# One mega-kernel reordered: shared expert between the convolutions, both expert passes as one pipeline of 80 chunks after four attention steps, FFN chunks ahead of the last norms

### What is the reference?

```python
xn = layernorm(x)                                    # no gain, no bias
# branch 1
h = conv1d_grouped(gelu(conv1d_grouped(xn)))         # width 128 -> 512 -> 128, 5 taps
h = layernorm(h + xn) * g0 + b0
for l in range(4):                                   # linear attention, 16 heads of 8
    q = gelu(h @ Wq + bq) + 0.21; k = gelu(h @ Wk + bk) + 0.21; v = h @ Wv + bv
    z = 1 / (q . mean_over_tokens(k) + 1e-6)         # per head and token
    kv = rope(k)^T v / n                             # per head, 8 x 8
    h = layernorm(rope(q) @ kv * z + h) * gA + bA
a = layernorm(gelu(h @ W1 + b1) @ W2 + b2 + h) * g2 + b2n
# branch 2: 64 experts of inner width 64, top 6 of 4 chosen groups, and a shared expert of 128
shared = (silu(xn @ sg.T) * (xn @ su.T)) @ sd.T
routed = sum over the 6 chosen experts e of w_e * (silu(xn @ eg_e.T) * (xn @ eu_e.T)) @ ed_e.T
out = x + a + shared + routed
```

### What was edited?

1. The shared expert runs on TensorE, VectorE and ScalarE between conv batches 1 and 2, ahead of the routing of part 1. Its buffers move out of the routing region (activations to `tmp`, weights to the end of `u`), its weights are loaded at the start, and its down projection alternates between two banks.
2. The norms of conv batches 2 and 3 are applied inside the attention loop, one per step, as later steps do it.
3. Attention steps 0 to 3 come first, then both expert passes as one pipeline of 80 chunks, then steps 4 to 15. The loads of the last chunks of pass 0 run on into pass 1, once the scatters of part 1 are done.
4. At the end the first FFN chunks go ahead of the last two attention norms, and VectorE no longer waits for the last normalised attention output before it handles the first FFN chunk.

```diff
-PHASES = (0, 3, 4, STEPS)
+EXPERTS_AT = 4
+DOWN_BANKS = (4, 7)
...
-        swg, swu, swd, shs0, shs1, shh0, shh1 = carve(u, [P, P, P] + [HALF] * 4)
+        swg, swu, swd = carve(u[:, 9 * N + BT * (H + 2) + H:], [P] * 3)
+        shs0, shs1, shh0, shh1 = carve(tmp, [HALF] * 4)
...
# SyncE
-            for p in range(PARTS):
+            def load_tile_experts(p):
...
+            load_tile_experts(0)
+            sp.wait_ge(shg_ps, XCHUNKS)
+            sp.dma_start(xn_fm[:, :], a["rope"]).then_inc(tables_in, 16)
...
+            load_tile_experts(1)
...
+            scatters_done(0)
+            sp.wait_ge(kvden_ps, EXPERTS_AT)
+            for r in range(RB + STORE_LAG):
+                load_rows(0, r // RB, r % RB)
             for p in range(PARTS):
                 i0 = p * LOOPS
...
                 for j in range(CHUNKS - 2 * RB, CHUNKS):
-                    if j + RB + STORE_LAG < CHUNKS:
-                        load_rows(p, i0 + (j + RB + STORE_LAG) // RB, (j + STORE_LAG) % RB)
+                    k = j + RB + STORE_LAG
+                    if k == CHUNKS and p + 1 < PARTS:
+                        scatters_done(p + 1)
+                    if k < CHUNKS or p + 1 < PARTS:
+                        load_rows(p + k // CHUNKS, i0 + k // RB, k % RB)
                     store_rows(p, i0 + j // RB, j % RB)
...
# VectorE
             route(0)
-            conv_norms(0)
+            dve.wait_ge(bias_added, 1)
+            conv_copy(0)
+            conv_copy(1)
+            shared_gated(0)
+            conv_stats(0)
+            shared_gated(1)
+            shared_sum(0)
+            conv_stats(1)
+            shared_gated(2)
+            shared_sum(1)
+            conv_scale()
+            for j in range(3, XCHUNKS):
+                shared_gated(j)
+                shared_sum(j - 1)
+            shared_sum(XCHUNKS - 1)
             route(1)
+            for b in (2, 3):
+                conv_copy(b)
+                conv_stats(b)
+            conv_scale()
             dve.wait_ge(te_out, 16 * PARTS)
...
-            for p in range(PARTS):
-                for b in range(2):
-                    dve.memset(hT[b][I:P, :], 0.0)
-                dve.drain()
-                pipeline(dve, p, [(1, keep_weights), (0, gated), (-1, even_columns), (-2, expert_rows)])
-                for r in range(RB):
-                    dve.wait_ge(rows_out[r], 16 * LOOPS * (p + 1))
-                attention(*PHASES[p + 1:p + 3])
+            for b in range(2):
+                dve.memset(hT[b][I:P, :], 0.0)
+            dve.drain()
+            pipeline(dve, [(1, keep_weights), (0, gated), (-1, even_columns), (-2, expert_rows)])
+            for r in range(RB):
+                dve.wait_ge(rows_out[r], 16 * PARTS * LOOPS)
+            attention(EXPERTS_AT, STEPS)
...
-            dve.wait_ge(xh_ready, B + STEPS)
...
# ScalarE
             for b in range(B):
+                if b == 2:
+                    act.wait_ge(de_out, 16 * B)
+                    for j in range(XCHUNKS):
+                        shared_silu(j)
+                if b == 3:
+                    normalized(0)
                 for g in range(CG):
                     conv_gelu(b, g)
...
-                    if n >= 3 and n > n0:
-                        normalized(B + n - 3)
-                        feature_major(B + n - 3, (0,))
+                    if n and n > n0:
+                        normalized(n + 1)
+                        feature_major(n + 1, (0,))
...
# TensorE
+            def shared():
+
+                pe.wait_ge(shared_in, 48)
+                pe.wait_ge(c1_done, 2 * CG)
+                shared_up(0)
+                shared_up(1)
+                for j in range(XCHUNKS):
+                    shared_down(j)
+                    if j + 2 < XCHUNKS:
+                        shared_up(j + 2)
+
             for b in range(B):
+                if b == 2:
+                    conv_turn(1)
+                    shared()
                 pe.wait_ge(x6_in[b % 2], 16 * NX6 * (b // 2 + 1))
...
             back(1)
+            conv_turn(3)
+            pe.wait_ge(back_done, 4)
...
                 ffn_up(0)
                 ffn_up(1)
-                back(B + STEPS - 2)
                 ffn_down(0)
                 ffn_up(2)
+                back(B + STEPS - 2)
                 ffn_down(1)
                 ffn_up(3)
                 back(B + STEPS - 1)
...
-            pipeline(pe, p, [(1, rows_T), (0, gate_up), (-1, gated_T), (-2, down)])
-                attention(n, PHASES[p + 2])
+            pipeline(pe, [(1, rows_T), (0, gate_up), (-1, gated_T), (-2, down)])
+            attention(EXPERTS_AT, STEPS)
```

More of the change, by code:

```diff
@@ L321, in is_first, with pipeline @@
             return isinstance(i, int) and i == 0 and s < 2
-        def pipeline(eng, part, stages):
-            base = part * LOOPS
+        def pipeline(eng, stages):
+            loops, chunks = PARTS * LOOPS, PARTS * CHUNKS
             def step(i, r):
@@ L329, in step @@
                     o = r + off
-                    if isinstance(i, int) and not 0 <= RB * i + o < CHUNKS:
+                    if isinstance(i, int) and not 0 <= RB * i + o < chunks:
                         continue
-                    stage(base + i + o // RB if isinstance(i, int) else i + o // RB, o % RB)
+                    stage(i + o // RB, o % RB)
             for s in range(-1, RB):
                 step(s // RB, s % RB)
-            with eng.Fori(base + 1, base + LOOPS - 1) as i:
+            with eng.Fori(1, loops - 1) as i:
                 for r in range(RB):
                     step(i, r)
-            for s in range((LOOPS - 1) * RB, CHUNKS + 2):
+            for s in range((loops - 1) * RB, chunks + 2):
                 step(s // RB, s % RB)
@@ L357, in _ @@
             sp.dma_start(ln2b_b[:, :], a["ln2_b"].rearrange("(a f) -> a f", a=1).broadcast_to([P, H])).then_inc(param_in, 16)
+            sp.dma_start(swg, a["sg"]).then_inc(shared_in, 16)
+            sp.dma_start(swu, a["su"]).then_inc(shared_in, 16)
+            sp.dma_start(swd, a["sd"]).then_inc(shared_in, 16)
             def store_pairs(b):
@@ L428, in store_rows, with scatters_done @@
                 sp.dma_start(ys_v[p][bass.ds((i - p * LOOPS) * RB + r, 1)], yo[r]).then_inc(rows_out[r], 16)
+            def scatters_done(p):
+                for g in range(p * GROUPS // PARTS, (p + 1) * GROUPS // PARTS):
+                    sp.wait_ge(scattered[g], 16 * TG8 * K)
+            scatters_done(0)
+            sp.wait_ge(kvden_ps, EXPERTS_AT)
+            for r in range(RB + STORE_LAG):
+                load_rows(0, r // RB, r % RB)
             for p in range(PARTS):
                 i0 = p * LOOPS
[L432 to L436, removed]
                 with sp.Fori(i0, i0 + LOOPS - 2) as i:
@@ L701, in pair_scale, with conv_copy, conv_stats, conv_scale @@
                 dve.drain().then_inc(stats_ready, 2)
[L703 to L715, removed]
-                    dve.drain()
-                    for t in range(BT):
-                        dve.bn_stats(stats[:, b % 2 * BT + t, :], o[:, t, :])
+            def conv_copy(b):
+                o = xo2[b % 2]
+                if b >= 2:
+                    dve.wait_ge(xh_ready, b - 1)
+                for hf in range(2):
+                    dve.wait_ge(res_ps, 2 * b + hf + 1)
+                    for q in range(2):
+                        ins = dve.tensor_copy(
+                            o[:, 4 * hf + 2 * q:4 * hf + 2 * q + 2, :].rearrange("p a (g c) -> p a g c", c=CW),
+                            bank[TURN_BANKS[b % 2][hf]][:, q * 2 * H:(q + 1) * 2 * H].rearrange("p (g a c) -> p a g c", a=2, c=CW))
+                    ins.then_inc(res_read, 1)
+                dve.drain()
+            def conv_stats(b):
+                if b >= 2:
+                    dve.wait_ge(xh_ready, 2)
+                for t in range(BT):
+                    dve.bn_stats(stats[:, b % 2 * BT + t, :], xo2[b % 2][:, t, :])
+            def conv_scale():
                 scale_of(2 * BT, EPS_LN, rstd2)
@@ L813, in shared_sum @@
                 dst = x_tm[:, j * CT:(j + 1) * CT, :].rearrange("p t f -> p (t f)")
-                dve.tensor_tensor(dst, dst, bank[4][:, :], ALU.add).then_inc(shd_read, 1)
+                dve.tensor_tensor(dst, dst, bank[DOWN_BANKS[j % 2]][:, :], ALU.add).then_inc(shd_read, 1)
             route(0)
-            conv_norms(0)
+            dve.wait_ge(bias_added, 1)
[13 more added lines that the diff above has]
+            shared_sum(XCHUNKS - 1)
             route(1)
+            for b in (2, 3):
+                conv_copy(b)
+                conv_stats(b)
+            conv_scale()
             dve.wait_ge(te_out, 16 * PARTS)
[L820 to L831, removed]
             dve.wait_ge(attn_in, 32)
@@ L834, in _ @@
             dve.drain().then_inc(shift_ready, 1)
-            attention(*PHASES[0:2])
+            attention(0, EXPERTS_AT)
             def gated(i, r):
@@ L891, in _ @@
```

(101 more changed lines are left out.)

7 lines of the change are left out of this document (1 added, 6 removed).

### What does the profiler show before the change?

One profiled execution on the slowest core, in us unless ns is written; L12 is line 12 of the kernel. 1 busy time (PEld: TensorE's weight loads), 2 busy tenths in 40 slices (PEclk: granted clock), 3 DMA queues, 4 the chain that ended last, 5 costly groups with the idle time before them and its releaser, 6 DMA issues.

```text
span 781.6 us, 15653 instructions
## 1 busy us (share of the span) xinstructions
PE 655.9 (84%) x4568; PEld 521.4 (67%) x4569; DVE 514.8 (66%) x1808; ACT 367.9 (47%) x751; POOL 494.8 (63%) x417
## 2 busy tenths in 40 slices
PE   1786594586996999996799999799999999969992
PEld 1722232254775999995699997588777887737672
DVE  6997499443376666663566665378777787731887
ACT  1643235126224655543555555265566655565430
POOL 1221787777777777706888888887888888860000
PEclk9999796788898999998999999899999999988996
DMA  9999995419613888842599996221222232220002
GB/s 318 164 187 330 191 394 216 146 51 400 233 50 104 257 266 266 268 162 72 132 236 251 251 252 163 36 35 52 34 36 36 35 37 35 35 30 1 1 28 81
DMA packets 71772, 114.73 MB, mean 147 GB/s; under 512 B 10658, under 2 KB 42660, under 8 KB 68772
## 3 DMA queue, kind: packets, MB, share of 16 engines
q1 hardware_dynamic: 41508, 88.76, 37.5%
q0 software_dynamic: 30208, 25.29, 17.5%
HBM read 55.02 MB, written 58.98 MB: 146 GB/s over the span
## 4 chain that ended last, share of the span: by engine, by line
PE 60%; DVE 17%; DMA 8%; ACT 6%; issue 4%; DVEq 3%; SPq 2%; ACTq 0%
PE bank L1454 9%; PE bank L1435 9%; PE bank L1264 8%; PE bank L1247 5%; PE bank L1427 4%; PE bank L1316 4%; DMA x_pairs<-arena 4%; PE bank L1317 4%; DMA arena<-x_pairs 3%; PE bank L1443 2%; PE bank L1161 2%; ACT u L976 2%; PE bank L1302 2%; PE bank L1151 2%; ACT u L919 1%
## 5 line engine op out<-in xcount | busy, mean ns | idle before, releaser
L493 POOL DMA_INDIRECT xn_r<-rows_out,addr x192 | 285.7, 1488 | 81.8 <-issue 58.2
L479 POOL DMA_INDIRECT rows_in<-xn_r,addr x192 | 190.7, 993 | 58.2 <-issue 51.2
L1435 PE MATMUL bank<-arena,u 128*128 x640 | 85.0, 276 | 0.7 <-ACT u L1087 0.7
L1454 PE MATMUL bank<-arena,u 128*128 x640 | 85.5, 278 | 0.0
L1454 PEld LDWEIGHTS bank<-arena,u 128*128 128x128 f32 x640 | 78.6, 194 | 0.5 <-issue 0.4
L1264 PE MATMUL bank<-u 128*128 128x130 f32 x512 | 68.0, 297 | 12.9 <-DVE u L756 12.9
L1435 PEld LDWEIGHTS bank<-arena,u 128*128 128x128 f32 x640 | 78.0, 192 | 1.2 <-issue 1.2
L1264 PEld LDWEIGHTS bank<-u 128*128 128x128 f32 x512 | 66.1, 211 | 13.7 <-DVE u L756 13.6
L1087 ACT ACTIVATE u<-bank 128x512 f32<-128x512 f32 x80 | 47.5, 597 | 57.9 <-PE bank L1427 57.8
L845 DVE TENSOR_TENSOR u<-u,bank 128x256 f32<-128x256 f32 x80 | 33.7, 421 | 58.1 <-ACT u L1095 58.1
L1247 PE MATMUL bank<-h_fm,w 128*128 128x512 f32 x128 | 62.7, 614 | 2.8 <-ACT u L976 2.7
(11 more groups left out here) (175 smaller groups left out, 1265.1 us busy)
## 6 DMA issues: line engine op xcount, KB each, us to landing
rows_in<-arena SPq DMA_DIRECT2D x20, 1032.0 KB, 16.5
u<-rows_in SPq DMA_DIRECT2D x80, 258.0 KB, 3.7
rows_out<-u SPq DMA_DIRECT2D x80, 256.0 KB
arena<-in_wgu SPq DMA_DIRECT2D x1, 4096.0 KB, 19.1
arena<-in_wed SPq DMA_DIRECT2D x1, 4096.0 KB, 29.9
arena<-x_pairs SPq DMA_DIRECT2D x16, 255.5 KB, 13.2
rows_in<-xn_r,addr POOLq DMA_INDIRECT x192, 6.5
xn_r<-rows_out,addr POOLq DMA_INDIRECT x192, 3.3
```

Of the source, the lines that this page charges most:

```text
L479: pool.indirect_dma_start(xs[p][:, :], bass.IndirectOffsetOnAxis(addr[:, q:q + 1].bitcast(U32), 0), xn_w[:, t, :], None).then_inc(scattere ...
L493: pool.indirect_dma_start(routed[:, t, :], None, ys[p][:, :], bass.IndirectOffsetOnAxis(addr[:, q:q + 1].bitcast(U32), 0), compute_op=ALU. ...
L1435: ins = pe.matmul(bank[2 + b][:, t * P:(t + 1) * P], xT[b][:, t * P:(t + 1) * P], wgu_sb[:, bass.ds(expert(r, t), 1), :].rearrange("p a v ...
L1454: ins = pe.matmul(bank[6 + b][:, t * P:(t + 1) * P], hT[b][:, t * P:(t + 1) * P], wed_sb[:, bass.ds(expert(r, t), 1), :].rearrange("p a v ...
```

### How long did it take before?

| | us |
|---|---|
| median of three runs | 779.81 |
| profiled execution, its own time | 783.73 |
| its span in the profile | 781.6 |
| TensorE matmul busy | 655.9 (84%) |
| VectorE busy | 514.8 (66%) |
| ScalarE busy | 367.9 (47%) |
| GpSimd busy | 494.8 (63%) |

### Did it help?

The edit saved 5.6% of the run time.

The kernel after takes 736.12 us (median of four runs, 735.81 to 736.39), against 780.92 us for the kernel before in the same session. The ratio is 0.9439, 95% interval 0.9405 to 0.9473: 44.8 us less. The forecast was 728 us, range 713 to 744.

The account below looks back on a forecast made before the run. TensorE's one fixed order was taken as the bound, held by routing, attention pipeline fills and the last norms. Savings of 28, 18, 3 and 6 us sum to 55, from 779.8 to 725; plus 3 for collisions gives 728 us, range 713 to 744.

Parts of the forecast that it names:

- The shared expert: Front of the kernel: run earlier, in TensorE's 12.5 us conv wait, it starts attention near 161 instead of 189: minus 28 us.
- The lone attention step: Attention step between the expert passes: 34 us alone, 16 us in a running pipeline; merged into the first group saves 18 us.
- The expert pipeline: Both expert passes: one fill and drain of the pipeline goes, saving 3 us.
- The tail: End of the kernel: TensorE's 4.4 us and VectorE's 24.6 us waits go partly; TensorE stays the limit, saving 6 us.
- GpSimd, the risk that was named: Scatters and gathers around the passes: stores before pass 1 may stall a little; gathers end near 686, ahead of FFN chunks.
- The slower outcome that the forecast priced at 785 us: VectorE's part 1 routing and the scatters slip, pass 1 stalls, late gathers hold the end; slower by over 1%: chance 0.01.
- The allowance of 3 us for collisions: Whole kernel: 3 us added to the summed 725 us for what collides, giving 728.

### Why was the prediction right, and which term was mis-sized?

**The outcome and its cause.** The kernel got 44.8 us faster (780.9 to 736.1, ratio 0.944) because TensorE, which works through one fixed order, waits less and runs faster behind the waits that went. In the two profiles, whose spans differ by 47.0 us, its idle time fell by 32.2 us (125.7 to 93.5). Its busy time fell by 14.8 us (655.9 to 641.1) for the same 4568 matmuls, as its mean granted clock rose from 0.933 to 0.970 of full speed; the forecast had no term for the clock. No single place explains the gain. Attention starts 20.0 us earlier; the attention step that stood alone between the expert passes is gone (27.5 us) for 11.2 us more in the first group; the expert passes and the later steps give 3.0 us; and the FFN tail gives 7.7 us. Kernels with one part alone confirm it. With only the shared expert moved, and the conv norms with it, the kernel took 764.6 us against 779.8 (15.3 less). With only the four attention steps run together, ahead of two adjacent expert pipelines, it took 768.3 (11.5 less). With the one expert pipeline of the new kernel cut in two it took 747.9. With the old end it took 745.2. The new kernel itself took 736.1 in one session and 740.2 in another, so the pipeline is worth 8 to 12 us and the end 5 to 9 by medians; by their stretches in the traces, 8.2 and 6.1 us. The parts add up to 40 to 48 us, the whole to 44.8.

**The shared expert: right in mechanism, mis-sized (28 us forecast, 20.0 seen).** Its work filled a 12.5 us wait for a conv input, and the routing of part 1 overlapped the last two conv batches, as forecast. A 6.6 us wait for the shared expert's weights went too, which the forecast did not name: they are now loaded at the start. The size missed at both ends. Before, TensorE's first attention instruction came at 184.8 us; 189, which the forecast took, falls into a later matmul of that step. After, it came at 164.8 us and not at 161. The forecast let routing run through to about 141 us; but its middle needs a count that TensorE makes, and that pair of matmuls stands behind conv batch 3 in TensorE's order. VectorE stood 8.9 us for it and finished the addresses near 153 us, and TensorE in turn waited 13.8 us for VectorE. The norms behind took 12 us where the forecast left 19, which gave part of it back. With the count moved into batch 3 TensorE's wait fell to 8.1 us, the way from conv batch 2 to attention from 59.1 to 53.5 us, and the kernel took 735.8 us against 740.2 beside it (736.1 in the earlier session). So this wait was on the path, for 4 to 6 us. What is left of TensorE's wait ends with a small fill of a constant on VectorE that stands behind the norms of conv batches 2 and 3, while step 0 of attention reads batch 0, normalised by 142.8 us; VectorE then waits 5.3 us for that step. Filled earlier, the constant might give back up to some 5 us, an estimate from that wait; no run tried it. The start also varies by itself: over five profiles with the same code ahead of attention the first turn came between 162.8 and 168.0 us (mean 166.1), and over two with the shared expert in its old place at 182.2 and 184.8 us (mean 183.5). By these means the term is worth about 17 us.

**The lone attention step: 18 us forecast, 16.3 seen, by two errors that nearly cancelled.** The forecast took 34 us for the step alone, less 16 for one more step in a running group. Cut at the same events the traces give 27.5 less 11.2. Part of the 34 us belonged to the start of the pass behind the step. And one more step in the first group cost less than the pace of the later ones: the three steps took 66.4 us and the four 77.7, with 14.8 us more work on TensorE and 3.6 us less idle time, since a wait of 4.2 us in the last of three steps is not there with four. (With only the shared expert moved, and so again three steps, a wait of 3.4 us stands at that place; with only the steps merged, none.) That the term came out near 18 is in part luck. The mechanism holds: alone, the step showed waits of 1.4, 4.3 and 0.4 us and matmuls at a granted clock of 0.88, with nothing else in TensorE's order to fill them.

**The expert pipeline: 3 us forecast; 1.8 us in the table, but worth 8.2 once the passes are adjacent.** The 3 us came from no row. The sum needed only how much shorter the passes get, and they went from 203.2 to 201.4 us. What the forecast did not see is that merging the steps alone makes the passes dearer, 207.8 us, as the lone step had hidden part of the restart. Two adjacent pipelines have a boundary at which the loads of the next pass stand in SyncE's order behind the last stores of this one. TensorE waited 4.7 us there, and then ran its first matmuls at half clock, 2.07 us for eight that otherwise take 1.06. The joined pipeline, whose loads run on into the next pass, has none of that: in the new kernel TensorE's waits in both passes come to 4.6 us, all at the start of the first. Early loads with two pipelines kept were not tried.

TensorE's clock has two levels in these rows, 1.2 and 2.4 GHz; the stretch around that boundary was granted 0.72 of full speed, while the passes at work were granted 0.98 to 1.00. The Trainium skill (TensorE: Matmul & The Clock Gate, "What's actually happening") says "the default state is throttled, and activity releases the throttle"; the trace agrees, with the doubled matmul times behind the idle 4.7 us.

**The tail: 6 us forecast, 7.7 seen.** TensorE's 4.4 us wait for the last norms went, and VectorE took FFN chunk 0 without its 24.6 us wait. With the old order put back the tail grew by 6.1 us, with waits of 4.2 and 23.0 us. The forecast counted waits alone; in the traces half of the 7.7 us is TensorE's busy time (71.6 to 67.8 us, granted clock 0.88 to 0.94), as matmuls behind the waits had run slowly. TensorE sets the pace of the tail, about 8.1 us per chunk, so most of VectorE's wait probably cost nothing; its wait and TensorE's order were not undone apart.

**GpSimd, the risk that was named, did not strike, but came close.** The forecast put the end of pass 0 near 335 us; its own terms (attention from 161, four steps in 78, a pass in 101) give 340, and TensorE took the first rows of pass 1 at 341.8. GpSimd issued the last scatter of part 1 at 332.6 us, the first load of pass 1 went out at 335.6, and no load held TensorE. The gathers ended near 696 us, ahead of their last use from 722 us on. With only the shared expert moved, GpSimd stood just 4.9 us between scatters and gathers, and pass 0 still took 99.0 us, as before. With the count made early the last scatter was issued at 334.8 us and TensorE did wait for that load, 0.7 us; both passes took 203.2 us instead of 201.4. So GpSimd's scatters stand next in the way of a still earlier attention. The slower outcome that the forecast priced at 785 us, all of the gain taken back, would be 780 by its own sum; in the new kernel nothing of it showed.

**The sum.** By the spans: 55 forecast, less 8.0 for the front, less 1.7 for the lone step, less 1.2 for the expert pipeline, plus 1.7 for the tail and 1.2 for the later steps gives 47.0. By medians it is 44.8. The allowance of 3 us for collisions stood in for none of these; that it brought the forecast (728 us) to 8 us from the result is luck.

**One bank or two for the shared down projection.** Before, TensorE waited 6.0 us in two waits until VectorE had read the one bank of the down projection; after, with two banks, no wait of that kind is left, though 4.8 us of waits for the gated values, which VectorE also makes, stand in that stretch. The Trainium skill (Perfetto Trace Analysis, "Matmuls") advises to rotate independent matmul groups through different PSUM banks, so that reading one overlaps the next group; the trace agrees in direction. The banks were not tried alone.

### What carries over to other kernels?

- An engine that runs a fixed order can wait for another that waits for it. When work is moved on one engine, look for the small instruction there that the other needs in the middle of its own chain: here a pair of matmuls of 0.6 us, standing behind a conv batch, held 4 to 6 us.
- Price a stage between two pipelines by the same events on both sides, and price what it hides as well: removing the lone step saved 27.5 us, cost 11.2 us in the first group, and by itself made the two passes 4.6 us dearer (203.2 to 207.8), which only the joined pipeline took away.
- Where two passes meet, look at the issue order: loads of the next pass that stand behind the last stores of this one start late. Here the loads and the pipeline were joined together, for 8.2 us.
- Count slow matmuls behind a wait with the wait: here 14.8 of 47.0 us were busy time at a lower granted clock.

### What did the runs show that was not expected?

- A gap of 4.7 us at the boundary of the two pipelines came with a loss of 8.2 us in all: 5.8 us idle, and 2.4 us in matmuls behind it that ran slowly (2.07 us and 1.83 us for groups that take 1.06).
- The same instructions ahead of attention took between 162.8 and 168.0 us from one execution to the next, and the same kernel had medians of 736.1 and 740.2 us in two sessions. Differences of 4 us and less between kernels of different sessions therefore say nothing here. Stretches behind the front agreed better: 201.4 us for both passes in all three profiles with the joined pipeline and the late count, 204.6 to 206.5 us for steps 4 to 15 in all profiles of the new kernel and of those made from it with steps 0 to 3 together.
